# Plain fp32 products for the projection to delta, B and C, and all diagonals of B on GpSimd, in a two-layer kernel with a selective scan

### What does this kernel compute?

```python
xz = einsum('bld,ed->ble', hidden_states, in_proj_weight)
x, z = xz[..., :di], xz[..., di:]
xp = pad(x, ((0, 0), (dc - 1, 0), (0, 0)))
x_conv = silu(sum(xp[:, w:w + l, :] * conv1d_weight[:, w] for w in range(dc)))
x_dbl = einsum('bld,ed->ble', x_conv, x_proj_weight)        # the projection
dt_low, Bm, Cm = x_dbl[..., :dr], x_dbl[..., dr:dr + dn], x_dbl[..., dr + dn:]
delta = softplus(einsum('blr,dr->bld', dt_low, dt_proj_weight) + dt_proj_bias)
deltaA = exp(einsum('bld,dn->lbdn', delta, -exp(A_log)))
dBu = einsum('bld,bln,bld->lbdn', delta, Bm, x_conv)
h = deltaA[t] * h + dBu[t];  y[t] = einsum('bdn,bn->bd', h, Cm[:, t])   # for each token t
y = (y + x_conv * D) * silu(z)
out = einsum('bld,ed->ble', y, out_proj_weight)
```

### Which lines change?

The convolved x and the projection's weights are no longer split: the projection is made by plain fp32 products. The part for delta stays with channels on partitions. The part for B and C now comes out with tokens on partitions (x_conv is the stationary operand, 32 columns move), and VectorE copies it from PSUM as `m_bT`; C alone is transposed back from it for the trip through DRAM. GpSimd makes all 16 diagonals of B, where it made eight and VectorE the other eight; it waits for the end of VectorE's softplus chain (`m_sp`) first. ScalarE's copies of B and C are gone, and z is read out of PSUM in another order.

```diff
@@ pe_mamba_pre: x_proj(k)
-                pe.wait_ge(m_xc_lo, DT * b + k + 1)
-                for part, (lo_c, hi_c) in enumerate(((0, DR), (DR, DR + 2 * DN))):
-                    for c in range(2):
-                        for a, w in passes():
-                            mm = nc.tensor.matmul(ps[0:hi_c - lo_c, 2 * c + part, :],
-                                                  (wx_hi, wx_lo)[w][:, k, lo_c:hi_c],
-                                                  (xc_hi, xc_lo)[a][:, k, c * BANK:(c + 1) * BANK],
...
+                pe.wait_ge(m_silu, DT * b + k + 1)
+                for c in range(2):
+                    mm = nc.tensor.matmul(ps[0:DR, 2 * c, :], wx[:, k, 0:DR], m_xc[:, k, c * BANK:(c + 1) * BANK],
+                                          start=k == 0, stop=k == DT - 1)
+                    if k == DT - 1:
+                        mm.then_inc(m_xd_full, 1)
+                for t in range(TILES):
+                    mm = nc.tensor.matmul(ps[:, 1, t * 2 * DN:(t + 1) * 2 * DN], m_xc[:, k, t * P:(t + 1) * P],
+                                          wx[:, k, DR:DR + 2 * DN], start=k == 0 and t == 0,
+                                          stop=k == DT - 1 and t == TILES - 1, skip_group_check=True)
+                if k == DT - 1:
+                    mm.then_inc(bc_full, 1)
@@ pe_mamba_pre: delta's second product, for e in range(DT)
+                if e == 1:
+                    pe.wait_ge(bt_read, b + 1)
+                    for t in range(TILES):
+                        mm = nc.tensor.transpose(ps[0:DN, 1 + 2 * (t // 4), (t % 4) * P:(t % 4 + 1) * P],
+                                                 m_bT[:, t, DN:2 * DN], ident[:, :])
+                        if t % 4 == 3:
+                            mm.then_inc(c_full, 1)
                 if e == 2:
                     pe.wait_ge(m_xd_lo, 2 * (b + 1))
-                    pe.wait_ge(m_xd_read, 4 * (b + 1))
+                    pe.wait_ge(m_xd_read, 2 * (b + 1))
+                    pe.wait_ge(c_read, 2 * (b + 1))
@@ pe_mamba_pre: ahead of the transposes of u
-            pe.wait_ge(m_z_read, DT * b + 1)
-            for t in range(TILES):
-                mm = nc.tensor.transpose(ps[:, 4, t * 2 * DN:(t + 1) * 2 * DN], m_bc[:, t * P:(t + 1) * P],
-                                         ident[0:2 * DN, 0:2 * DN])
-            mm.then_inc(bt_full, 1)
             for half in range(2):
                 if half:
                     pe.wait_ge(m_z_read, DT * (b + 1))
-                    pe.wait_ge(bt_read, b + 1)
                 else:
-                    pe.wait_ge(m_z_read, DT * b + 3)
+                    pe.wait_ge(m_z_read, DT * b + 2)
@@ pe_mamba_scan
-            pe.wait_ge(diag_b, DIAG_POOL * b + 1)
+            pe.wait_ge(diag_b, DN * b + 1)
...
-            pe.wait_ge(diag_b, DIAG_POOL * (b + 1))
-            pe.wait_ge(diag_b_rest, (DN - DIAG_POOL) * (b + 1))
+            pe.wait_ge(diag_b, DN * (b + 1))
@@ act_mamba_pre
-                act.wait_ge(m_silu, DT * b + e + 1)
-                nc.scalar.activation(xc_hi[:, e, :], m_xc[:, e, :], ACT.Copy).then_inc(m_xc_hi, 1)
...
-            for c in range(2):
-                act.wait_ge(m_xd_full, 4 * b + 2 + c + 1)
-                nc.scalar.activation(m_bc[:, c * BANK:(c + 1) * BANK], ps[0:2 * DN, 2 * c + 1, :],
-                                     ACT.Copy).then_inc(m_xd_read, 1)
...
-            for e in (0, 2, 3, 1):
+            for e in (2, 3, 0, 1):
                 act.wait_ge(m_in_full, 16 * b + 8 + 2 * e + 2)
...
-            act.wait_ge(bt_full, b + 1)
-            nc.scalar.activation(m_bT[:, :, :].rearrange("p t n -> p (t n)"), ps[:, 4, 0:2 * DN * TILES],
-                                 ACT.Copy).then_inc(bt_read, 1)
@@ dve_mamba_pre
-            def xc_low(e):
-                dve.wait_ge(m_xc_hi, DT * b + e + 1)
-                nc.vector.tensor_tensor(xc_lo[:, e, :], m_xc[:, e, :], xc_hi[:, e, :].bitcast(F32),
-                                        ALU.subtract).then_inc(m_xc_lo, 1)
...
+            dve.wait_ge(bc_full, b + 1)
+            nc.vector.tensor_copy(m_bT[:, :, :].rearrange("p t n -> p (t n)"),
+                                  ps[:, 1, 0:2 * DN * TILES]).then_inc(bt_read, 1)
+            for c in range(2):
+                dve.wait_ge(c_full, 2 * b + c + 1)
+                nc.vector.tensor_copy(m_bc[:, c * BANK:(c + 1) * BANK], ps[0:DN, 1 + 2 * c, :]).then_inc(c_read, 1)
...
-            dve.wait_ge(bt_read, b + 1)
-            for n in range(DIAG_POOL, DN):
-                nc.vector.tensor_scalar(m_dB[b][:, n, :], ident[:, :], m_bT[:, TILES - 1, n:n + 1], None,
-                                        ALU.mult).then_inc(diag_b_rest, 1)
@@ pool_mamba_scan
             pool.wait_ge(bt_read, b + 1)
             pool.wait_ge(m_bc_out, 16 * (b + 1))
-            for n in range(DIAG_POOL):
+            pool.wait_ge(m_sp, 5 * DT * (b + 1))
+            if b:
+                pool.wait_ge(m_in_full, 16 * (b + 1))
+            for n in range(DN):
                 nc.gpsimd.tensor_scalar(m_dB[b][:, n, :], ident[:, :], m_bT[:, TILES - 1, n:n + 1], None,
                                         ALU.mult).then_inc(diag_b, 1)
             for e in range(DT):
                 nc.gpsimd.tensor_scalar(m_dD[:, e, :], ident[:, :], skip_d[:, e:e + 1], None,
                                         ALU.mult).then_inc(diag_d, 1)
```

More of the change, by code:

```diff
@@ L146, in program @@
         win_lo = place(late, "win_lo", [P, KD, 2 * DI], F32R)
-        wx_hi = place(late, "wx_hi", [P, DT, DR + 2 * DN], F32R)
-        wx_lo = place(late, "wx_lo", [P, DT, DR + 2 * DN], F32R)
+        wx = place(late, "wx", [P, DT, DR + 2 * DN])
         wdt_hi = place(late, "wdt_hi", [P, DI], F32R)
@@ L193, in program @@
         m_delta = place(mem, "m_delta", [P, DT, S])
[L194 to L200, removed]
+        m_u = place(mem, "m_u", [P, DT, S])
+        m_y = place(mem, "m_y", [P, DT, S])
         m_xc = place(mem, "m_xc", [P, DT, S])
@@ L217, in program @@
         m_dl_l = place(low_mem, "m_dl_l", [P, S], F32R)
-        m_bc = place(low_mem, "m_bc", [2 * DN, S])
+        m_bc = place(low_mem, "m_bc", [DN, S])
         low_mem.close()
@@ L274, in program @@
                 "g_dn_full", "g_res"))
-        (mw_in, mw_hi, mw_lo, m_pad, m_in_full, m_in_read, m_z_read, m_tap, m_conv, m_silu, m_xc_hi, m_xc_lo, m_xd_full,
-         m_xd_read, m_xd_lo, m_bc_out, m_dt_full, m_dt_act, m_sp, m_pre, bt_full, bt_read, ut_full, ut0_read, ut1_read,
-         c_in0, c_in1, c_in2, c_in3, da_done, ub_done, diag_b, diag_b_rest, diag_d,
+        (mw_in, mw_hi, mw_lo, m_pad, m_in_full, m_in_read, m_z_read, m_tap, m_conv, m_silu, m_xd_full,
+         m_xd_read, m_xd_lo, m_bc_out, m_dt_full, m_dt_act, m_sp, m_pre, bc_full, bt_read, c_full, c_read, ut_full, ut0_read, ut1_read,
+         c_in0, c_in1, c_in2, c_in3, da_done, ub_done, diag_b, diag_d,
          db_done, scan_done, hc_done, y_added, yt_full, yz_done, y_hi, y_lo, m_o_full, m_o_added) = (
@@ L281, in program @@
                 "mw_in", "mw_hi", "mw_lo", "m_pad", "m_in_full", "m_in_read", "m_z_read", "m_tap", "m_conv", "m_silu",
-                "m_xc_hi", "m_xc_lo", "m_xd_full", "m_xd_read", "m_xd_lo", "m_bc_out", "m_dt_full", "m_dt_act",
-                "m_softplus", "m_pre", "bt_full", "bt_read", "ut_full", "ut0_read", "ut1_read",
-                "c_in0", "c_in1", "c_in2", "c_in3", "da_done", "ub_done", "diag_b", "diag_b_rest", "diag_d", "db_done",
+                "m_xd_full", "m_xd_read", "m_xd_lo", "m_bc_out", "m_dt_full", "m_dt_act",
+                "m_softplus", "m_pre", "bc_full", "bt_read", "c_full", "c_read", "ut_full", "ut0_read", "ut1_read",
+                "c_in0", "c_in1", "c_in2", "c_in3", "da_done", "ub_done", "diag_b", "diag_d", "db_done",
                 "scan_done", "hc_done", "y_added", "yt_full", "yz_done", "y_hi", "y_lo", "m_o_full",
@@ L328, in program @@
         STEPS = 8
-        DIAG_POOL = DN // 2
         LOAD_ROWS = (4, 6, 5, 1, 0, 2, 3, 7, 12, 13, 10, 8, 11, 9, 14, 15)
@@ L436, in _ @@
             for b in range(B):
-                sp.wait_ge(m_xd_read, 4 * (b + 1))
-                sp.dma_start(bc_dram[2 * DN * b:2 * DN * (b + 1), :], m_bc[:, :]).then_inc(m_bc_out, 16)
+                sp.wait_ge(c_read, 2 * (b + 1))
+                sp.dma_start(bc_dram[2 * DN * b + DN:2 * DN * (b + 1), :], m_bc[:, :]).then_inc(m_bc_out, 16)
                 sp.wait_ge(m_bc_out, 16 * (b + 1))
@@ L1003, in pe_mamba_scan @@
             for v in range(1, RING):
-                pe.wait_ge(diag_b, DIAG_POOL * b + v + 1)
+                pe.wait_ge(diag_b, DN * b + v + 1)
                 for e in range(2):
@@ L1483, in mamba_weights @@
             flat3 = "p k n -> p (k n)"
-            parts, at = [], 0
-            for hi, lo, cols in ((win_hi, win_lo, KD * 2 * DI), (wx_hi, wx_lo, DT * (DR + 2 * DN)),
-                                 (wdt_hi, wdt_lo, DI), (wout_hi, wout_lo, DT * D)):
```

(25 more changed lines are left out.)

### What did one profiled run look like?

One profiled execution on the slowest core, in us unless ns is written; L12 is line 12 of the kernel. 1 busy time (PEld: TensorE's weight loads), 2 busy tenths in 40 slices (PEclk: granted clock), 3 DMA queues, 4 the chain that ended last, 5 costly groups with the idle time before them and its releaser, 6 DMA issues.

```text
span 1704.0 us, 32939 instructions
## 1 busy us (share of the span) xinstructions
PE 1591.1 (93%) x10396; PEld 1420.3 (83%) x10396; DVE 1386.5 (81%) x2329; ACT 1243.3 (73%) x2317; POOL 772.4 (45%) x741
## 2 busy tenths in 40 slices
PE   8999999999999999999998899878888888888998
PEld 7899889988998899889987688667778677777888
DVE  7888878887887788778876667799897799897997
ACT  6777777777777677767775555699996899984443
POOL 4454444444444444444443111049884099791000
PEclk9999999999999999999999999999999999999999
DMA  2100000000000000000000100023230032240000
GB/s 100 32 20 19 27 29 18 18 25 31 16 16 26 28 16 15 25 28 15 15 7 1 52 0 0 4 72 106 98 106 16 3 123 102 99 149 1 8 19 26
DMA packets 25112, 64.24 MB, mean 38 GB/s; under 512 B 2832, under 2 KB 8976, under 8 KB 24784
## 3 DMA queue, kind: packets, MB, share of 16 engines
q1 hardware_dynamic: 25040, 63.31, 11.1%
HBM read 60.94 MB, written 2.36 MB: 37 GB/s over the span
## 4 chain that ended last, share of the span: by engine, by line
PE 63%; POOL 18%; issue 8%; DVE 7%; ACT 2%; DMA 0%; POOLq 0%; DVEq 0%; ACTq 0%; SPq 0%
POOL m_h L2602 15%; PE ps L590 11%; PE ps L552 11%; PE ps L575 7%; PE ps L507 7%; PE ps L603 5%; PE ps L530 5%; PE ps L825 4%; PE ps L732 3%; PE ps L837 2%; PE ps L753 2%; POOL prob L2464 1%; DVE m_delta L2284 1%; POOL prob L2457 1%; PE ps L905 1%
## 5 line engine op out<-in xcount | busy, mean ns | idle before, releaser
L2464 POOL TENSOR_SCALAR prob<-prob,rinv 128x128 f32<-128x128 f32 (+7 forms) x256 | 229.3, 903 | 211.6 <-DVE rinv L1760 205.2
L2457 POOL TENSOR_SCALAR prob<-prob 128x128 f32<-128x128 f32 (+7 forms) x256 | 188.9, 738 | 282.0 <-ACT prob L1176 273.5
L2602 POOL TENSOR_TENSOR m_h<-m_h,m_C 128x1024 f32<-128x1024 f32 x128 | 300.2, 2375 | 27.3 <-DVE m_h L2351 27.0
L2351 DVE TENSOR_TENSOR_SCAN m_h<-m_y,ps 128x1024 f32<-128x1024 f32 x128 | 288.5, 2279 | 20.2 <-ACT m_y L1574 10.5
L1726 DVE TENSOR_TENSOR pt_lo<-ps,pt_hi 128x512 fp32r<-128x512 f32 (+2 forms) x320 | 189.6, 605 | 80.0 <-ACT pt_hi L1189 78.2
L1719 DVE CUSTOM_DVE_ANT_0 prob<-prob,bias 128x128 f32<-128x128 f32 (+7 forms) x256 | 214.1, 854 | 7.3 <-POOL prob L2457 4.1
L1176 ACT ACTIVATE prob<-ps 128x128 f32<-128x128 f32 (+7 forms) x256 | 165.9, 653 | 66.2 <-PE ps L552 65.6
L1189 ACT ACTIVATE pt_hi<-ps 128x512 fp32r<-128x512 f32 (+2 forms) x320 | 163.0, 531 | 66.0 <-PE ps L575 63.9
L1182 ACT ACTIVATE prob<-prob,nmax 128x128 f32<-128x128 f32 (+7 forms) x256 | 198.2, 776 | 3.1 <-DVE nmax L1719 2.0
L1568 ACT ACTIVATE m_u<-m_uT,m_bT 128x256 f32<-128x256 f32 x448 | 185.6, 503 | 0.1
L983 PE MATMUL ps<-ident,m_h 128*128 128x128 f32 x1024 | 139.0, 279 | 44.0 <-POOL m_h L2602 43.9
(11 more groups left out here) (283 smaller groups left out, 4086.6 us busy)
## 6 DMA issues: line engine op xcount, KB each, us to landing
m_C<-bc_dram SPq DMA_DIRECT2D x64, 512.0 KB, 3.7
wqk_raw<-wqk_in SPq DMA_DIRECT2D x16, 512.0 KB, 3.4
wv_raw<-wv_in SPq DMA_DIRECT2D x16, 256.0 KB, 2.6
wo_raw<-wo_in SPq DMA_DIRECT2D x16, 256.0 KB, 2.8
q_raw<-wgu_in SPq DMA_DIRECT2D x8, 256.0 KB, 2.7
raw<-wgu_in SPq DMA_DIRECT2D x1, 2048.0 KB, 8.3
out<-x SPq DMA_DIRECT2D x8, 256.0 KB, 2.1
x<-x_in SPq DMA_DIRECT2D x2, 512.0 KB, 4.5
```

The source lines that it names most:

```text
L2351: nc.vector.tensor_tensor_scan(m_h[:, 2 * (v % 2) + e, :], m_da[:, 2 * (v % 2) + e, :], drive(e), 0.0, ALU.mult, ALU.add).then_inc(scan_do ...
L2457: nc.gpsimd.tensor_scalar(prob[:, at:at + n], prob[:, at:at + n], CLIP, -CLIP, ALU.min, ALU.max).then_inc(s_clipped, 1)
L2464: nc.gpsimd.tensor_scalar(prob[:, at:at + n], prob[:, at:at + n], rinv[:, k:k + 1], 1.0, ALU.mult, ALU.mult).then_inc(norm_done, 1)
L2602: nc.gpsimd.tensor_tensor(state, state, m_C[:, v, :], ALU.mult).then_inc(hc_done, 1)
```

### How fast was the old version?

| what | before |
| --- | --- |
| time, median of 3 runs | 1708.71 us (1706.16 to 1711.94) |
| the profiled execution | 1705.78 us, span 1704.0 us |
| TensorE busy | 1591.1 us, 93% |
| VectorE busy | 1386.5 us, 81% |
| ScalarE busy | 1243.3 us, 73% |
| GpSimd busy | 772.4 us, 45% |
| mean granted clock of TensorE | 0.99 |
| GpSimd's h*C (L2602) | 128 of them, 300.2 us busy, 27.3 us idle before them |
| the chain that ended last | TensorE 63%, GpSimd 18%, issue 8%, VectorE 7%, ScalarE 2% |

### What was expected?

GpSimd was taken to decide, its diagonals waiting for the last m_u: 5.0 + 1 - 1.8 - 0.5 = 3.7 us per batch, 7.4 for two, giving 1716 us, 8 times in 10 between 1708 and 1723.

### What happened to the run time?

Change in run time: +0.54%.

The changed kernel takes 1717.76 us (median, 1715.19 to 1722.21) against 1708.15 us of the kernel before: ratio 1.0054, 95% interval 1.0042 to 1.0066, slower by 9.6 us. The spans of the two profiled executions, 1704.0 and 1715.8 us, differ by a little more, 11.8 us; 1.5 us of that lie ahead of the Mamba block.

What follows compares the result with a forecast made beforehand.

Steps and rivals of the forecast that it cites:

- The late first h*C: GpSimd at the scan's start: 16 diagonals at 0.706 us plus 2.42 after the last m_u, first h*C 5.0 us later.
- The hold-up behind it: TensorE's products with D's diagonals wait for GpSimd's list and hold up the next states, another 1 us per batch.
- The catching-up: GpSimd's later h*C pairs: 0.16 us idle before each lets it regain 1.5 to 2 us in a half.
- the other outcome that the prediction named: Scan paced by ScalarE, VectorE rid of eight diagonals, stage 2 us earlier: all delay made up, 1706 us; no separate chance.
- The projection: Plain fp32 products on TensorE, 3.2 us per chunk against 2.9; with the earlier start, 0.5 us gained per batch.
- an earlier start: Projection without xc_hi and the 1.15 us xc_lo starts earlier, returning 1 to 2 us against 1.2 lost.
- its own upper bound: Eight narrow products per chunk on TensorE: at most 1.9 us, likelier 1.3.

### Why was the prediction right, and where its steps were off?

**The main cause.** The kernel became slower by 9.6 us (1708.15 to 1717.76) chiefly because GpSimd's list of diagonals, 16 of B and four of D, starts only when VectorE's softplus chain has ended with the last m_u, and takes 11.7 us directly ahead of the first h*C, GpSimd's product of a state with C. This was forecast. With the list cut back to eight of B's diagonals, and the new projection kept, the kernel took 1710.37 us (ratio to before 1.0016, 1.0001 to 1.0031), although the list still waited for the chain: at that length the first h*C came 7.7 us after the last m_u, no later than the 8.7 and 7.9 of the kernel before. With only the long list behind the softplus chain put into the kernel before, it took 1714.31 us (1.0033, 1.0023 to 1.0043). The excesses of the two parts, 0.0016 and 0.0033, add up to a ratio of 1.0049, inside the interval of the whole change, 1.0042 to 1.0066.

**The forecast.** The prediction said 1716 us, between 1708 and 1723, with a chance of 0.64 for slower. The measured 1717.76 us lies inside. That the sum came this near is in part luck, because errors of its terms cancelled: 3.7 us were forecast for each batch, and between the two traces the batches lost 4.4 and 6.1 us.

**The late first h*C was over-sized.** The prediction took 16 diagonals at 0.706 us each and the first h*C 5.0 us late. They took 9.36 us, 0.585 each: the 0.706 came from a group of eight whose first two took 0.87 and 1.30 us while VectorE was still in its chain, the others 0.60, and the new wait takes that overlap away. Measured from the last m_u, the first h*C came at 11.9 us instead of 8.7 and 7.9 in the two batches, 3.2 and 4.0 us late.

**The hold-up behind it was under-sized.** The prediction gave 1 us to the products with D's diagonals waiting on TensorE. The third h*C came 20.3 and 19.6 us after the last m_u instead of 13.3 and 12.8, another 3.7 and 2.9 us. Two things add up there: TensorE waited 5.25 us and then made those products at the 1.2 GHz level in 6.59 us instead of 3.74. The half clock was not in the prediction, though the granted clock of the kernel before, 0.50 behind an earlier wait, was there to be read. Making D's diagonals first removed both and returned only about 2 us (1715.68 us), because TensorE's next step, the adding of the first state, needs the first h*C itself and stands ahead of the expansion for the fourth state: it waited 4.26 us there.

**The catching-up was right in kind, and larger.** Forecast were 1.5 to 2 us in a half, and the sum took 1.8 us per batch; 6.9 us late at the third h*C became 4.6 us at the 34th, where GpSimd's unbroken stretch ends, in the first batch, 6.8 became 3.9 in the second, and behind it nothing more was made up. So the other outcome that the prediction named, that all of the delay is made up and the time is 1706 us, did not come. GpSimd ran 32 h*C in 74.66 us, without the waits of 0.17 us before each pair that it had in the kernel before.

**The projection was wrong in the second batch.** The prediction expected a gain of 0.5 us per batch: chunks of 3.2 us against 2.9, and an earlier start. The first batch gained 0.6 us. The second lost 2.2 us, and 3.9 us in the traced execution with eight diagonals back on VectorE. There the first chunk waits for VectorE's residual of the first batch, not for the split of x, so nothing starts earlier, and four chunks back to back last 14.0 us instead of 11.8, or 15.7 us in that other execution, where the granted clock was down to 0.50 for part of them. A chunk costs 3.5 us because the 16 narrow passes do not go by their 32 moving columns: they take 1.70 us, 0.107 each, nearly what the kernel before pays for passes of 128 columns, 0.117 (3.74 / 32). Each brings its own 128 columns of weights. The Trainium skill, on the page "TensorE: Matmul & The Clock Gate", section "LDWEIGHTS (loading the stationary operand)", makes the time of such a load a matter of the columns of the stationary operand; an estimate by its formula is 107 ns for 128. The spacing of 0.107 us in this trace agrees, though the records of the loads themselves last 0.192 us each (median) and overlap the products. The prediction took 1.3 us for these products where its own upper bound was 1.9.

**What stays open.** With the list waiting for delta's second product instead of the end of the softplus chain, the trace shows the list off the path in the first batch and delaying the scan less in the second: the first h*C came 6.2 and 7.4 us after the last m_u, and the 34th ended 88.8 and 89.2 us after it instead of 94.9 and 94.3. The median of that kernel, 1712.2 us, does not show the whole of it, as four of its ten times are some 10 us longer. The traced one of these had its second projection at half the clock. Long times at a mean clock of 0.979 or less stand only among kernels with the plain products (one of six of the changed kernel, 1722.21 us; one of ten with eight diagonals back on VectorE, 1719.35 us), and none among the 27 of the kernel before or the ten with the split projection and the long list. That points at the new projection, but only one long execution was traced, and why the clock fell in some executions and not in others was not tried.

### What carries over to other kernels?

When work is moved to an engine with time to spare, look at what that engine does next: GpSimd was busy for 45% of the span, but a list of 11.7 us put directly ahead of its first link in a chain cost 4 us a batch. Work whose input is ready early only helps if its wait lets it start early; VectorE paid 0.8 us for the diagonals beside its chain, and the wait that spared it put the 34th h*C 6.1 us later; with half the diagonals the same wait cost nothing. Before an operand split is given up, count the passes that replace it: here a pass with 32 moving columns took 0.107 us, where one with 128 took 0.117.

### What did the runs show of the hardware that was not expected?

TensorE's granted clock can stay at its lower level while the engine is busy without a break: in one execution it fell after a wait of 2.03 us and stood at 0.50 for 21 us of plain fp32 products with TensorE busy for all of them (14.00 of 14.00 us and 7.00 of 7.00), where the same products, after a wait of 2.04 us, ran at 1.00 in another execution, and in a third came back to 1.00 within 6 us. The one case cost 14 us.

Where VectorE's chain and GpSimd's diagonals ran side by side, they did not share the loss: the diagonals took 22.60 us instead of 9.36, and the chain 23.8 us instead of 23.0.
